# A graph convolution and a mixture of experts on one core: the second layer norm applied behind the first-layer product, and the second half of a tile one step nearer to the first

## The diff under test

T2 turns x1 itself. F1 is therefore the product of x1, and VectorE then multiplies its 296 columns by the row's reciprocal deviation and adds the bias in one operation (`layer1`), from which the logits, the shared hidden values and the expert hidden values are read. The mean is taken out by the weights: the mean row of W1 is subtracted from it, as before, but that row no longer holds the mean of the bias. ScalarE's `norm_x1` and the scale and shift of x1 on GpSimd are gone; the bias is loaded to all partitions. T2 and F1 of a tile move from three steps behind to two, T3 and F2 from five to four, the result from six to five, and in a step T2 now stands behind the edge sums. Steps 0 to 5 are rewritten: the first rows of the tiles' windows are known a step earlier, and step 5 holds F1 of tiles 1 to 3 and F2 of tiles 0 and 1. The flag that chooses the general path is read behind the loops.

```diff
-S_W, S_STATS, S_T2, S_F1, S_GATE, S_T3, S_F2, S_OUT = 1, 2, 3, 3, 4, 5, 5, 6
-STORE_LAG = 9
+S_W, S_STATS, S_T2, S_F1, S_GATE, S_T3, S_F2, S_OUT = 1, 2, 2, 2, 3, 4, 4, 5
+STORE_LAG = 8
...
-GATHER_AT = {3: 5, 4: 6}
+GATHER_AT = {3: 5, 5: 6}
...
-        z, z1 = sb("z", [P, 2, D]), w_nat[:, 2:4, :]
+        z, layer1 = sb("z", [P, 2, D]), w_nat[:, 2:4, 0:F1]
...
-            sp.dma_start(bias1[:, 0:EXP], b1.rearrange("e f -> (e f)").rearrange("(a k) -> a k", a=1)).then_inc(s_small, 16)
-            sp.dma_start(bias1[:, EXP:LOGIT], bs1.rearrange("(a k) -> a k", a=1)).then_inc(s_small, 16)
-            sp.dma_start(bias1[:, LOGIT:F1], bg.rearrange("(a k) -> a k", a=1)).then_inc(s_small, 16)
             sp.dma_start(w2_nat[:, 0:2, :], W2.rearrange("(c e) f d -> (e f) c d", c=2)).then_inc(s_w2, 16)
             for t in range(2, RING):
                 load_x(Tile(None, t))
+            sp.dma_start(bias1[:, 0:EXP], b1.rearrange("e f -> (e f)").partition_broadcast(P)).then_inc(s_bias, 16)
+            sp.dma_start(bias1[:, EXP:LOGIT], bs1.partition_broadcast(P)).then_inc(s_bias, 16)
+            sp.dma_start(bias1[:, LOGIT:F1], bg.partition_broadcast(P)).then_inc(s_bias, 16)
...
+                if weights is None:
+                    return
+                some = slice(some.start, some.stop, 2)
...
-                if s.c >= S_GATE:
-                    gate(s.back(S_GATE))
+                if s.c == 4:
+                    gate(Tile(None, 0))
+                elif s.c == 5:
+                    gate(Tile(None, 1))
+                    edge_low(Rows(None, LOW_AT[5]))
+                    gather(Rows(None, GATHER_AT[5]))
+                    gate(Tile(None, 2))
...
-            def norm_x1(t):
-                q = t.c % 2
-                act.wait_ge(s_shift, t.number(S_STATS + 3))
-                if t.at_least(2):
-                    act.wait_ge(s_t2, t.number(1 - 2))
-                nc.scalar.activation(z1[:, q, :], x1[:, t.c % RING, :], ACT.Identity, bias=shift[:, 1, q:q + 1],
-                                     scale=scale[:, 1, q:q + 1]).then_inc(s_z1, 1)
...
-                if s.c >= 3:
-                    norm_x1(s.back(3))
-                if s.c >= S_GATE:
-                    gate_exp(s.back(S_GATE))
+                if s.c == 3:
+                    high2(Tile(None, 0))
                 if s.c > 0:
                     norm_x(s.back(-1))
                 if s.c == 0:
                     first_layer_high()
-                if s.c in (3, 4):
-                    high2(s.back(3))
+                elif s.c == 4:
+                    high2(Tile(None, 1))
+                    gate_exp(Tile(None, 0))
+                elif s.c == 5:
+                    gate_exp(Tile(None, 1))
+                    high2(Tile(None, 2))
+                    high3(Tile(None, 0))
+                    high2(Tile(None, 3))
+                    gate_exp(Tile(None, 2))
+                    high3(Tile(None, 1))
                 if rows:
                     edge_norm(rows, s)
...
-                if s.back(S_STATS).exists():
-                    norm_x1(s.back(S_STATS))
...
             def T2(t):
-                pe.wait_ge(s_z1, t.number(1))
+                pe.wait_ge(s_x1, t.number(1))
                 if t.at_least(1):
                     pe.wait_ge(s_bH, t.number())
                     pe.wait_ge(s_bL, t.number())
                 for c in range(DC):
-                    last = pe.transpose(pZ[:, c * P:(c + 1) * P], z1[:, t.c % 2, c * P:(c + 1) * P], ident)
+                    last = pe.transpose(pZ[:, c * P:(c + 1) * P], x1[:, t.c % RING, c * P:(c + 1) * P], ident)
                 last.then_inc(s_t2, 1)
 
             def F1mm(t):
                 pe.wait_ge(s_bH, t.number(1))
                 pe.wait_ge(s_bL, t.number(1))
                 if t.at_least(2):
-                    pe.wait_ge(s_hc, t.number(1 - 2))
+                    pe.wait_ge(s_layer1, t.number(1 - 2))
                 split_mm(pF[t.c % 2][:, 0:F1], full(bH, bL, t.c % 2, w1H, w1L, DC)).then_inc(s_f1, 1)
...
-                if s.c == 4:
+                if s.c == 3:
+                    T2(Tile(None, 0))
+                elif s.c == 4:
                     pe.wait_ge(s_w1L, DC)
                     pe.wait_ge(s_dread, 3)
-                    F1mm(s.back(4))
+                    F1mm(Tile(None, 0))
+                    T2(Tile(None, 1))
                 elif s.c == 5:
                     pe.wait_ge(s_dread, 4)
-                    F1mm(s.back(4))
+                    F1mm(Tile(None, 1))
                 edge_sums(s.back(-1))
-                if s.c == 3:
+                if s.c == 2:
+                    count_edges(range(2))
+                elif s.c == 3:
+                    count_edges(range(2, K // J4))
                     pe.wait_ge(s_dread, 2)
                     pick_deg(3)
+                elif s.c == 4:
+                    pe.wait_ge(s_rows, 1)
                     pick_deg(4)
-                elif s.c == 4:
-                    count_edges()
-                elif s.c == S_T3:
-                    pe.wait_ge(s_rows, 1)
+                elif s.c == 5:
+                    T2(Tile(None, 2))
                     pe.wait_ge(s_dread, 5)
-                    T3(s.back(S_T3))
-                if s.c >= 3:
-                    T2(s.back(3))
-                if s.c == S_F2:
+                    T3(Tile(None, 0))
+                    F1mm(Tile(None, 2))
+                    T2(Tile(None, 3))
+                    T3(Tile(None, 1))
                     pe.wait_ge(s_w2L, 2)
                     pe.wait_ge(s_ready, 1)
                     pe.wait_ge(s_dread, 6)
-                    F2mm(s.back(S_F2))
-                    F1mm(s.back(3))
+                    F2mm(Tile(None, 0))
+                    F1mm(Tile(None, 3))
+                    F2mm(Tile(None, 1))
...
+                if s.back(-1).exists():
+                    edge_sums(s.back(-1))
                 if s.back(S_T2).exists():
                     T2(s.back(S_T2))
-                if s.back(-1).exists():
-                    edge_sums(s.back(-1))
                 if s.back(S_W).exists():
                     Wmm(s.back(S_W))
...
             def gate_top(t):
+
                 q = t.c % 2
                 dve.wait_ge(s_f1, t.number(1))
-                v.tensor_copy(lg[:, q, :], pF[q][:, LOGIT:F1]).then_inc(s_lg, 1)
-                dve.wait_ge(s_lg, t.number(1))
-                v.tensor_scalar(g3v[:, q, 0:FE], pF[q][:, EXP:LOGIT], 0.0, 0.5, ALU.max, ALU.mult).then_inc(s_hs, 1)
-                v.max(top[:, q, :], lg[:, q, :]).then_inc(s_top, 1)
+                dve.wait_ge(s_rs, t.number(S_STATS + 1))
+                if t.known() and t.c == 0:
+                    dve.wait_ge(s_bias, 16 * 3)
+                v.scalar_tensor_tensor(out=layer1[:, q, :], in0=pF[q][:, 0:F1], scalar=rstd[:, 1, q:q + 1], in1=bias1[:], op0=ALU.mult,
+                                       op1=ALU.add).then_inc(s_layer1, 1)
+                dve.wait_ge(s_layer1, t.number(1))
+                v.tensor_scalar(g3v[:, q, 0:FE], layer1[:, q, EXP:LOGIT], 0.0, 0.5, ALU.max, ALU.mult).then_inc(s_hs, 1)
+                v.max(top[:, q, :], layer1[:, q, LOGIT:F1]).then_inc(s_top, 1)
...
                 v.scalar_tensor_tensor(out=hc[:, q, :].rearrange("p (e f) -> p e f", e=NE),
-                                       in0=pF[q][:, 0:EXP].rearrange("p (e f) -> p e f", e=NE), scalar=0.0,
+                                       in0=layer1[:, q, 0:EXP].rearrange("p (e f) -> p e f", e=NE), scalar=0.0,
                                        in1=g3v[:, q, FE:FE + NE].unsqueeze(2).to_broadcast(shape), op0=ALU.max, op1=ALU.mult)
...
-            def counts():
-
-                dve.wait_ge(s_cnt_sum, 1)
-                done(v.tensor_reduce(after_all[:], bank[3][0:1, COUNTS].rearrange("p (t j) -> p t j", j=2), AX_X, ALU.add))
+            def row_starts():
+                dve.wait_ge(s_cnt_sum, 2)
+                done(v.tensor_reduce(after_all[:], bank[4][0:1, COUNTS].rearrange("p (t j) -> p t j", j=2), AX_X, ALU.add))
+                done(v.tensor_scalar(per_tile[:], after_all[:], after_all[:, 0:1], -2.0, ALU.subtract, ALU.mult))
+                dve.wait_ge(s_bound, 1)
+                v.tensor_tensor(row0[:], per_tile[:], row_bound[0:1, :], ALU.min).then_inc(s_rows, 1)
+
+            def count_check():
                 v.tensor_tensor(own_count[:], after_all[:, 0:1], after_all[:, OWN:OWN + 1], ALU.subtract)
+                dve.wait_ge(s_rows, 1)
                 done(v.tensor_tensor(per_tile[:, 0:TP - 1], after_all[:, 0:TP - 1], after_all[:, 1:TP], ALU.subtract))
                 done(v.tensor_reduce(per_max[:], per_tile[:, 0:TP - 1], AX_X, ALU.max))
                 done(v.scalar_tensor_tensor(out=worst[:], in0=per_max[:], scalar=float(FIRST * P // WIN), in1=own_count[:],
                                             op0=ALU.mult, op1=ALU.max))
-                v.tensor_scalar(crowded[:], worst[:], float(FIRST * P), None, ALU.is_gt)
```

(143 more changed lines are left out.)

26 lines of the change are left out of this document (9 added, 17 removed).

## The computation

```python
def layernorm(x):
    return (x - mean(x)) / sqrt(var(x) + 1e-5)

# graph part: deg from the edges, norm = rsqrt(deg[row]) * rsqrt(deg[col])
h = layernorm(x) @ W.T + b                                  # 512 -> 512
x1 = x + relu(segment_sum(norm[:, None] * h[row], col))

# expert part: 8 experts, the best 2, 32 hidden values each, and one shared expert
z1 = layernorm(x1)
logits = z1 @ Wg + bg                                       # 512 -> 8
weights, selected = top_k(logits, 2); weights = softmax(weights)
h = relu(einsum('d,edf->ef', z1, W1) + b1)                  # 512 -> 8 x 32
out = sum_e(comb[e] * (h[e] @ W2[e] + b2[e]))
out += 0.5 * (relu(z1 @ Ws1 + bs1) @ Ws2 + bs2)
result = x1 + out
```

## Baseline

| | |
|---|---|
| time, median of 3 | 659.91 us (659.04 to 660.16) |
| time of the profiled execution | 659.39 us |
| its span in the profile | 657.6 us |
| TensorE matmuls busy | 629.0 us (96%) |
| VectorE busy | 517.2 us (79%) |
| GpSimd busy | 412.4 us (63%) |
| ScalarE busy | 356.8 us (54%) |
| TensorE on the chain that ended last | 90% |
| VectorE on it | 6% |

### One profiled run, no edit

How to read it: one execution, slowest core, us unless ns; L and a number is a source line. 1 busy time by engine, 2 the same in 40 slices (tenths; PEclk the granted TensorE clock), 3 DMA queues, 4 the chain that set the end, 5 groups by cost and what they waited for, 6 DMA issues and landing times.

```text
span 657.6 us, 14624 instructions
## 1 busy us (share of the span) xinstructions
PE 629.0 (96%) x3649; PEld 546.3 (83%) x3649; DVE 517.2 (79%) x1640; ACT 356.8 (54%) x738; POOL 412.4 (63%) x1056
## 2 busy tenths in 40 slices
PE   4889699999999999999999999999999999999996
PEld 3768588888888888888888888888888888888884
DVE  8979788788888878888777887778777777877764
ACT  6646356666555556655455545555455555545532
POOL 1767577777777777777565555555555555555551
PEclk9989799999999999999999999999999999999999
DMA  7431745544555444445433333333433333331011
GB/s 186 143 114 49 210 143 151 172 145 144 150 171 168 151 144 144 144 168 168 129 97 96 113 112 111 96 96 109 115 112 97 96 99 117 112 104 50 32 49 51
DMA packets 45866, 79.87 MB, mean 121 GB/s; under 512 B 11190, under 2 KB 11319, under 8 KB 45842
## 3 DMA queue, kind: packets, MB, share of 16 engines
q1 hardware_dynamic: 44082, 73.85, 35.6%
q0 software_dynamic: 1760, 5.77, 3.8%
HBM read 48.29 MB, written 31.31 MB: 121 GB/s over the span
## 4 chain that ended last, share of the span: by engine, by line
PE 90%; DVE 6%; issue 1%; POOL 1%; DMA 1%; ACT 1%; SPq 0%; ACTq 0%; DVEq 0%; POOLq 0%
PE bank L1076 72%; PE bank L1114 5%; PE bank L1070 5%; PE bank L1061 3%; PE bank L1131 2%; PE bank L1132 1%; DVE both L1297 1%; DVE both L1312 1%; DVE st L1316 1%; POOL xg L528 1%; PE bank L1056 1%; DMA win<-edge_rows 0%; DMA dst_i<-in_dst_dram 0%; DVE hL L1475 0%; DVE split L1465 0%
## 5 line engine op out<-in xcount | busy, mean ns | idle before, releaser
L1076 PE MATMUL bank<-wH,split 128*128 128x512 f32 x624 | 209.2, 396 | 1.1 <-DVE split L1465 1.1
L1076 PE MATMUL bank<-w1H,split 128*128 128x296 f32 x632 | 142.7, 299 | 0.0
L1076 PEld LDWEIGHTS bank<-wH,split 128*128 128x128 f32 x624 | 117.5, 188 | 26.7 <-ACT split L828 1.9
L856 ACT ACTIVATE w_nat<-both,shift,scale 128x512 f32<-128x512 f32 x79 | 64.5, 816 | 116.7 <-POOL shift L547 116.7
L1076 PE MATMUL bank<-wL,split 128*128 128x512 f32 x312 | 123.5, 396 | 0.0
L849 ACT ACTIVATE both<-bank,dis 128x512 f32<-128x512 f32 x79 | 54.5, 690 | 108.8 <-PE bank L1076 108.8
L1076 PEld LDWEIGHTS bank<-w1H,split 128*128 128x128 f32 x632 | 106.8, 188 | 3.7 <-issue 0.2
L653 POOL TENSOR_TENSOR both<-both,xr 128x512 f32<-128x512 f32 x79 | 101.4, 1284 | 3.0 <-ACT both L849 1.5
L598 POOL TENSOR_TENSOR pick<-same,gw 128x16 f32<-128x16 f32 x79 | 17.1, 216 | 127.4 <-DVE same L1499 127.3
L1485 DVE COPY lg<-bank 128x8 f32<-128x8 f32 x79 | 13.2, 167 | 103.8 <-PE bank L1076 103.8
L1076 PE MATMUL bank<-w1L,split 128*128 128x296 f32 x316 | 88.6, 300 | 0.0
(11 more groups left out here) (207 smaller groups left out, 1338.5 us busy)
## 6 DMA issues: line engine op xcount, KB each, us to landing
xr<-in_x_dram SPq DMA_DIRECT2D x78, 256.0 KB, 2.8
out_dram<-both SPq DMA_DIRECT2D x78, 256.0 KB, 2.1
win<-edge_rows SPq DMA_DIRECT2D x73, 258.0 KB, 2.8
edge_rows<-staged SPq DMA_DIRECT2D x18, 516.0 KB, 2.7
w_nat<-in_L_gnn_W_dram SPq DMA_DIRECT2D x1, 1024.0 KB, 5.4
edge_rows<-first_rows SPq DMA_DIRECT2D x2, 512.0 KB, 6.4
w_nat<-in_L_ffn_W_dram SPq DMA_DIRECT2D x4, 128.0 KB
w_nat<-in_L_ffn_W_dram SPq DMA_DIRECT2D x1, 512.0 KB, 3.8
```

Source lines behind the costliest of these rows:

```text
L856: nc.scalar.activation(z1[:, q, :], x1[:, t.c % RING, :], ACT.Identity, bias=shift[:, 1, q:q + 1], scale=scale[:, 1, q:q + 1]).then_inc(s_ ...
L1076: last = mm(out, l, r, start=(i == 0), stop=(i == len(groups) - 1))
```

## Forecast, written ahead of the run

TensorE was taken to bound the kernel from about 80 us to the end of its loops. Tail -4.8, head +0.5 and staged loops +4 gave -0.3 us: 659.0 us, range 654.0 to 663.5.

## On the chip

Run time went up by 5.4%.

The changed kernel takes 695.30 us (median of 4, 693.63 to 697.85) for 660.03 us of the kernel before beside it: ratio 1.054, 95% interval 1.052 to 1.0559. It is slower by 35 us; 659.0 us had been forecast, with 663.5 as the upper end.

A forecast was written before the change was run, and what follows sets the result against it.

The forecast's parts named there:

- TensorE bounds the kernel, so only waits can change: From about 80 us to the loops' end: TensorE steps in 7.5 us without a gap, its work per tile unchanged.
- The step that failed: Chain from VectorE's expert onehots to GpSimd's x1: times taken from the old rows, moved by 0.3 us.
- a few tenths of slack: Loop steps after the staged ones with edge tiles: they keep a few tenths of slack, so no loss was counted.
- The first operation on F1: VectorE's 167 ns copy of 8 columns becomes an operation on 296 columns: 0.46 us, 0.3 us more.
- +4 us in the staged steps, as x1 comes late for T2: Loops with edge staging: T2 waits for x1, about 0.25 us lost in each of some 15 steps with an edge tile.
- The tail, -4.8 us, as one step less is left at the end: End of the kernel: one step of 5.3 us falls away, 0.5 us comes back in two steps; -4.8 us.
- The head, +0.5 us for the crowded step 5: Step 5 holds three second halves, with about 3 us more VectorE work; the head taken as 0.5 us longer.
- The strongest way to the slower side, 664 us: x1 comes 0.3 us too late in all 30 staged steps and crowded step 5 costs 2 us: 664 us.

## Review

### Why the prediction was wrong

**What costs the 35 us.** The scaled first layer was put into SBUF, and two VectorE operations that had read F1 in PSUM now read it there: the relu of the 32 shared columns, and the hidden operation (relu of the 256 expert columns times the gate's weights). The relu is now held up by GpSimd's residual, the operation that gives x1 (1.27 us), and the hidden operation holds up GpSimd's power of the variance (`rstd`). With the same kernel and only this layer kept in PSUM, the time was 664.9 us in place of 695.3: 30.4 of 35.3 us.

The relu took 0.19 us from PSUM; from SBUF, begun while GpSimd made x1, it ended with x1 and took 0.57 us in an unstaged step (ends at 442.82 and 442.78), and 0.18 us from SBUF where x1 had 0.1 us left to run. The hidden operation (0.41 us, both tensor inputs in SBUF) fell into GpSimd's power, which went from 0.79 to 1.23 us, that is by about its length; with its first input in PSUM the power took 0.79 us again. With the relu alone put back to PSUM the kernel took 678.0 us, with the hidden operation alone 667.3 us (the operation put back then leaves out scale and bias).

Both inputs in SBUF are not enough for a wait. A subtraction of 128x40 with both inputs in SBUF lies inside the same power. It does so in the kernel before as well, in all 56 powers over 128x2 between T1 of tile 6 and T1 of tile 78, and they take 0.78 to 0.80 us. Which part of GpSimd's operation has to be met was not measured.

The Trainium skill, "SBUF — State Buffer", section "Who interferes with whom", has this rule: a VectorE instruction with two SBUF inputs contends with a GpSimd instruction that reads SBUF, a `tensor_scalar` in a 2-port mode contends with GpSimd too, and the one that comes second is blocked for the whole instruction of the first. The trace agrees for the relu, a `tensor_scalar` begun 0.74 us after x1 and ended 0.04 us behind it, though no row shows in which mode it ran. For the hidden operation and the power the trace agrees that they contend. It does not agree in the order, as far as the profile's start times tell: the power began 0.14 us ahead (439.46 and 439.60), and it was the one held up.

The trace of the kernel before already held one such case, outside the loops:

```profile
74.46 1.29 POOL L657 TENSOR_TENSOR staged<-g_z,staged 128x512 f32<-128x512 f32 x1
74.67 1.14 DVE L1508 CAST g<-g3v 128x80 fp32r<-128x80 f32 x1
```

This VectorE copy from SBUF ends at 75.81, GpSimd's operation at 75.75. The 78 others of its kind took 0.19 to 0.21 us.

**Why it is worth so much.** Together the waits close a loop of VectorE and GpSimd: x1 ends, the relu may end, VectorE goes through its fixed order to the expert onehots, GpSimd picks, takes the power and makes the next x1. This loop is 7.86 us long and TensorE's step 7.5 us, so TensorE no longer sets the step. 42 unstaged steps lost 14.6 us, 30 staged ones 21.5 us, of which 7.4 us stay with the layer in PSUM. That the new schedule is not needed for it was shown by the kernel before with nothing changed but VectorE's copy: all 296 columns to SBUF in place of 8, read from there, took 701.5 us for 660.0. (That copy is itself 0.3 us longer, which is part of these 41.5 us.)

**"TensorE bounds the kernel, so only waits can change": half held.** TensorE's instructions stayed, and what it lost was waiting. But TensorE bounds the changed kernel no longer: its share of the chain that ended last fell from 90% to 41%.

**The step that failed: that apart from the longer first operation every duration stays as the old trace shows it.** The prediction took the chain from the onehots to x1 from the old rows and moved it by 0.3 us. But the old durations of the relu and the power held only while these operands lay in PSUM, and the diff changed just that, from `pF[q]` to `layer1[:, q]`: the relu went from 0.19 to 0.57 us and the power from 0.79 to 1.23. In the unstaged steps it therefore gave "a few tenths of slack" and no loss; they lost 14.6 us.

**The first operation on F1: mis-sized.** 0.46 us was forecast, it took 0.53 us, 0.36 us more than the copy where 0.3 was taken.

**+4 us in the staged steps, as x1 comes late for T2: near, but only half of the effect.** The forecast was 0.25 us in each of some 15 steps, those with an edge tile, and nothing in the others. With the layer in PSUM the 30 staged steps took 235.9 us for 228.5 before: +7.4 us. Every second step, where T2 waits for x1 (0.27 to 0.49 us in 14 of the 15), took 4.5 us more in all, close to the 4. The other 15 took 2.9 us more. There T2 does not wait, but F1 does, as in this step of the kernel with the layer in PSUM:

```profile
223.09 0.66 DVE L1473 TENSOR_TENSOR split<-bank,split 128x512 fp32r<-128x512 f32 x1
223.43 0.39 PE L1071 MATMUL bank<-w,hH 123*128 123x512 f32 x1
223.85 0.37 PE L1071 MATMUL bank<-w1H,split 128*128 128x296 f32 x1
```

F1 (the third line) begins 0.42 us after the product before it, where it was 0.24 in the kernel before, and 0.10 us after VectorE has split the turned x1 (L1473). VectorE is late there because its order begins with the longer first operation, and this follows the F1 of the step before. With the first operation cut to the 8 logit columns (0.23 us for 0.53) the other 15 steps lost nothing (0.7 us less than before), the steps with T2's wait lost 2.7 us, together 1.9, and the whole took 655.7 us.

**The tail, -4.8 us, as one step less is left at the end: right where nothing else disturbs.** With the layer in PSUM the stretch from T1 of tile 78 to the end took 30.3 us for 35.1 before. In the changed kernel it took 32.4, and the gain was 2.8 us.

**The head, +0.5 us for the crowded step 5: too small.** T1 of tile 6 came 2.6 us later in the changed kernel and 5.6 us later with the layer in PSUM, of which 1.3 us were already there at T1 of tile 0. In both, step 5 took 18.3 to 18.5 us for 14.2, and F1 of tile 2 began 4.10 and 3.55 us after TensorE had last worked, as VectorE does a gate and the edge degrees ahead of tile 2's split. An estimate of VectorE's added work alone did not show this wait. In single executions of the five kernels with this head T1 of tile 6 came 1.9 to 5.7 us later than before, so the head's cost is known only to some us.

**The strongest way to the slower side, 664 us: far off.** It let x1 come later by a few tenths and so varied the forecast mechanism instead of asking for another one.

What stays open: the unstaged steps with the layer in PSUM took 7.49 us for 7.52 before, 1.3 us in 42 steps. T2 behind the edge sums, T2 without a wait for z1 and ScalarE's freed time were not told apart there.

### What to carry to other kernels

When a diff moves an operand of a VectorE operation from PSUM to SBUF, look in the timeline for what GpSimd does at that moment, and reckon with two cases: VectorE's operation runs to the end of GpSimd's, or GpSimd's is longer by the whole of VectorE's. Not every pair waits, as the 128x40 subtraction shows, so look for the same form in the old trace: one instruction far longer than its equals, ending with an operation of the other engine, is the sign. It is shown as busy, not as idle. A short operation in a fixed order matters by what stands behind it: the 32-column relu alone was worth 17.3 us of the time, in 79 tiles of 0.19 us each. Where a stage takes what the step before made, ask also what the next step's stages find late: here 2.9 of 7.4 us were lost in the steps that had been priced at nothing.

### What the runs showed of the hardware

These pairs overlapped freely while VectorE's operation had an input in PSUM: a relu of 0.19 us ran inside GpSimd's x1 of 1.28 us, and a hidden operation of 0.42 us inside its power of 0.79 us. With all inputs in SBUF the same pairs took 0.57 us (relu) and 1.23 us (power). A relu from SBUF that began inside x1 ended 0.03 to 0.05 us behind it, in all 71 loop steps of the changed kernel whose relu is in the trace. A subtraction of 128x40 (0.19 us) with both inputs in SBUF lay inside the power without a stretch of either. The first operation, with one input in PSUM and one in SBUF, writes to SBUF and takes 0.53 us inside x1 as well. The first operation over 296 columns took 0.53 us whether it wrote to SBUF (526 ns) or back to the same PSUM columns (534 ns), so the in-place form was not dearer.
